# A two-layer relational graph network: the first quad of layer 1 is built in 42 slots instead of 28

## The edit

It edits one list. The 48 tiles of the first quad are dealt to 42 slots (46 less 4), not to 28 (32 less 4). The dense units of the first quad begin at slot 50, not 36, and those of the last quad at slot 226, not 222. The stretches between are one or two slots shorter; the last keeps its 14. The stretches end at slot 240 of 245, where they ended at 236.

```diff
-    LENGTHS = [32, 27, 24, 22, 21, 20, 18, 18, 18, 18, 14]
+    LENGTHS = [46, 25, 23, 21, 20, 19, 17, 17, 17, 17, 14]
```

## What the kernel has to compute

```python
def _rgcn_layer(x, W, self_w, b, src, dst, edge_type, num_nodes):
    xW = jnp.einsum('ni,rio->rno', x, W)
    msg = xW[edge_type, src]
    agg = jax.ops.segment_sum(msg, dst, num_segments=num_nodes)
    return agg + x @ self_w + b
h = jax.nn.relu(_rgcn_layer(x, W1, self_w1, b1, src, dst, edge_type, N_NODES))
out = _rgcn_layer(h, W2, self_w2, b2, src, dst, edge_type, N_NODES)
x = _layernorm(x + out, axis=-1)
```

## Where the time went without the edit

| | before |
|---|---|
| median of 3 runs (lowest, highest) | 1250.63 us (1245.0, 1250.95) |
| the profiled execution, its span | 1250.26 us, 1248.5 us |
| PE busy | 1140.0 us (91%) |
| PE weight load busy | 1022.3 us (82%) |
| VectorE busy | 516.5 us (41%) |
| ScalarE busy | 340.9 us (27%) |
| GpSimd busy | 892.3 us (71%), of it 910 gathers |
| mean granted TensorE clock | 0.955; 1.00 from 0 to 90 us, 0.94 to 0.95 from 120 to 270 us |

### Profiler output for the unedited kernel

The page is one execution under the profiler, slowest core; times in us unless marked ns, Lnnn a source line. Parts: engine busy times, 40 slices in busy tenths (PEclk is TensorE's granted clock), DMA queues, the critical chain, the costliest instruction groups (busy, mean ns, idle before and its releaser), DMA issues. The chain is left out here.

```text
span 1248.5 us, 27541 instructions
## 1 busy us (share of the span) xinstructions
PE 1140.0 (91%) x8448; PEld 1022.3 (82%) x8449; DVE 516.5 (41%) x1466; ACT 340.9 (27%) x438; POOL 892.3 (71%) x936
## 2 busy tenths in 40 slices
PE   3888899998989999998986899989898999999998
PEld 3467788888979999997873789889897999998787
DVE  7875555544333333334324423233233333434432
ACT  4220111111454544322213500000014444432323
POOL 7567677777677777777736677777777777776775
PEclk9999999999979999998987989999997999999898
DMA  4454444444434444444325554555433444443444
GB/s 121 116 188 133 125 130 133 150 139 143 130 110 118 125 114 129 121 117 120 115 59 164 167 167 148 158 169 169 145 105 109 128 120 122 129 119 115 116 119 133
DMA packets 78437, 163.59 MB, mean 131 GB/s; under 512 B 16519, under 2 KB 48869, under 8 KB 78364
## 3 DMA queue, kind: packets, MB, share of 16 engines
q0 software_dynamic: 43680, 119.33, 33.4%
q1 hardware_dynamic: 34684, 43.27, 10.8%
HBM read 147.59 MB, written 14.95 MB: 130 GB/s over the span
## 5 line engine op out<-in xcount | busy, mean ns | idle before, releaser
L464 POOL DMA_INDIRECT rows<-in_x_dram,src_now x465 | 450.3, 968 | 176.1 <-issue 109.6
L464 POOL DMA_INDIRECT rows<-hidden,src_now x445 | 424.5, 954 | 151.3 <-issue 102.7
L1080 DVE TENSOR_TENSOR sums<-sums,bank 128x192 f32 x678 | 239.1, 353 | 555.2 <-PE bank L628 233.8
L599 PE MATMUL bank<-weights,packed 128*125 128x256 f32 x1216 | 304.5, 389 | 0.2
L673 PE MATMUL bank<-sums 128*128 128x192 f16 x2760 | 274.6, 250 | 9.3 <-DVE sums L1140 9.3
L628 PE MATMUL bank<-onehot,rows 128*128 128x96 f32 x1880 | 258.5, 286 | 17.8 <-DMA rows<-hidden,src_now 7.0
L615 PEld LDWEIGHTS bank<-onehot,rows 128*128 128x128 f32 x1760 | 241.8, 200 | 37.9 <-issue 18.2
L673 PEld LDWEIGHTS bank<-sums 128*128 128x128 bf16 x2760 | 241.6, 101 | 37.0 <-issue 14.1
L628 PEld LDWEIGHTS bank<-onehot,rows 128*128 128x128 f32 x1880 | 242.2, 202 | 26.8 <-issue 21.8
L615 PE MATMUL bank<-onehot,rows 128*128 128x96 f32 x1760 | 245.1, 283 | 19.0 <-DVE onehot L1073 6.6
L599 PEld LDWEIGHTS bank<-weights,packed 128*125 128x125 f32 x1216 | 218.2, 192 | 25.2 <-issue 0.6
(11 more groups left out here) (106 smaller groups left out, 376.9 us busy)
## 6 DMA issues: line engine op xcount, KB each, us to landing
quad_dram<-sums SPq DMA_DIRECT2D x40, 240.0 KB, 2.3
sums<-quad_dram SPq DMA_DIRECT2D x10, 960.0 KB, 5.6
rows<-in_x_dram,src_now POOLq DMA_INDIRECT x465
rows<-hidden,src_now POOLq DMA_INDIRECT x445
weights<-in_L_gnn_W_dram SPq DMA_DIRECT2D x16, 256.0 KB
own<-in_x_dram SPq DMA_DIRECT2D x20, 125.0 KB
hidden<-result SPq DMA_DIRECT2D x20, 125.0 KB
own<-hidden SPq DMA_DIRECT2D x20, 125.0 KB
```

The costliest lines, as they stand in the source:

```text
L464: return pool.indirect_dma_start(out=rows[:, buf, :], out_offset=None, in_=table, in_offset=bass.IndirectOffsetOnAxis(ap=index, axis=0))
L599: mm = pe.matmul(ps_out[:, :], packed[:, h, r, :], weights[:, r, h, :], start=(h, r) == parts[0], stop=False)
L1080: return dve.tensor_tensor(part, part, to, ALU.add)
```

## A guess before measuring

The prediction took GpSimd's gathers, 1.25 us a slot, to set the end of layer 1's mixed part. From 1250.6 us it took 13 us of early waits and added 7 us for later slots: about 1244 us, range 1234 to 1254 us.

## On the chip

Slower: a run takes 0.61% more time than it did.

The changed kernel takes 1255.16 us (median of 11 runs, 1253.2 to 1260.98) and the kernel before, beside it, 1247.47 us (11 runs, 1244.88 to 1252.46). The ratio is 1.0061, 95% interval 1.0045 to 1.0077: it is slower, by 7.7 us in the medians. Timed again on another occasion the same kernel had 1.0082 (1.0058 to 1.0105). The forecast was 1244 us, so it missed its range and its direction.

A forecast was written before the change was run, and what follows sets the result against it.

The forecast's parts named there:

- The gathers as the bound: Mixed part of layer 1: gathers on GpSimd, 1.25 us a slot unless TensorE holds a row buffer, set the end.
- I expect 13 of the 17 us to go: 27 to 103 us: of GpSimd's waits for TensorE, 17 us beyond issue, thinner builds in the first slots remove 13.
- The split stays where it is and holds the rest: First quad's stretch: the split of x, left in its slots, keeps what remains of the 17 us after 13 go.
- That is 7 us: Later slots: the same dense work in 17 slots for 18 costs about 0.04 us a slot more, over some 187 slots.
- Clearing after the last dense product: End of layer 1's mixed part: clearing starts four slots later and should still end before the loop wants it.
- The way to slower that was named: Split and VectorE hold the first stretch, 4 us saved, some 13 us paid later: 1259 us; slower by over 0.5% 0.13.

## Looking back

### Why the prediction was wrong

The main cause of the outcome: in the mixed part of layer 1, the 245 slots ahead of the loop, TensorE's own time, its work plus its waits for VectorE, sets the pace, and the change left its work as it was and made its waits 6.2 us longer (31.9 to 38.1 us). The kernel became 7.7 us slower, ratio 1.0061 (1.0045 to 1.0077). In five kernels with the same work the time followed the waits, against the kernel before: 3.9 us fewer waits and 4.1 us faster (x split in every third slot), 2.2 fewer and 1.7 faster (the changed kernel with x split in every fourth slot), 0.6 fewer and 2.1 faster (only the last dense product late), 2.0 more and 1.1 slower (the changed kernel with the last dense product back in its place), 6.2 more and 7.6 slower (the change; 7.6 from the ratio). The second to fourth of these times cannot be told from no change. A sixth kernel, with 6.6 us of dense matmuls left out, showed the work's side of it.

**The gathers as the bound: wrong, and the step that failed first.** The prediction counted as gain 13 us of what GpSimd waited for TensorE at the start, and took it that gathers at 1.25 us a slot set the end. But GpSimd waits for TensorE whenever TensorE is behind, and a gather made earlier is worth something only if TensorE can use it. In the kernel before, the gathers from 150 to 240 already took 1.32 us each (119.1 us for 90), not 1.25. With 80 of the 1200 dense matmuls of layer 1 left out of the changed kernel, 6.6 us of work, it ran at a ratio of 1.0035 (1.0017 to 1.0053) to the kernel before, where it had 1.0061 and 1.0082: the stretches thick with dense products answer to TensorE's work. The early lead itself was no gain. When gather 150 started, 7.1 us ahead, TensorE had been busy for 11.6 us less than in the kernel before (169.1 for 180.7 us) and had waited 4.4 us more: the lead was work not yet done, and smaller than that work. The prediction had the rows for it, 2.53 us of matmuls without a gap for two slots, and used them only for what was moved.

**"I expect 13 of the 17 us to go": 3.6 us went.** Gather 40 started at 78.5 us for 82.1. The prediction held the builds for what slows the first quad, the products that make its matrix of counts out of 48 tiles. What keeps TensorE waiting there is above all the hand-over of the split of x into bf16 parts: each piece goes from TensorE to ScalarE to VectorE, and the next one waits for it on TensorE, every second slot. With builds spread thinner TensorE arrived at that wait sooner and stood there longer, 7.8 us for 5.9 us, and also waited more for the builds' step operands, which VectorE makes between its other work (9.2 us for 6.0 us). When the pieces came every fourth slot in the same changed kernel, the split's waits were gone, gather 40 started at 67.3 us (11.2 us earlier, 6.8 of it by fewer waits and 4.4 by work put off), and the kernel took 1244.3 us, ratio 0.9986 (0.9971 to 1.0001). In the kernel before, with the pieces every third slot, 3.7 us were won (ratio 0.9967, 0.9947 to 0.9987) without any other change of the slots. "The split stays where it is and holds the rest" named the right obstacle, and gave it 4 of 17 us instead of most.

**"That is 7 us" for the later slots: too small.** In the first trace of the changed kernel the gathers were 7.1 us ahead at gather 150 and the loop started 4.2 us late, so 11.3 us were given back; in the second trace they were 2.8 us ahead and the loop 9.6 us late, 12.4 us. Of the 11.3 us, 9.2 are work that had been put off (130.5 us busy with 1201 matmuls, for 121.3 us with 1121) and 1.9 are waits; in the second trace 10.5 and 2.0. So the term for the work, 7 us, was too small by 2.2 and 3.5 us in the two traces, and the sum had no term for TensorE's waits for VectorE at the start of nearly every stretch. In the whole mixed part nine builds waited 17.7 us for their spot operand (one of the two that VectorE makes for a build), about 2 us each, against eight and 15.8 us. Where these waits come from is seen in VectorE's timeline. After the last dense product of a quad it adds the quad (1.44 us for four), then a group product, and only then makes the spot operand (0.68 us) that the first build of the next stretch needs. In the changed kernel around 265 us that build starts at 267.62 us, after 1.78 us of waiting:

```profile
264.50 1.44 DVE L1140 TENSOR_TENSOR sums<-sums,bank 128x96 f32 x4 [0.59 <-PE bank L673]
266.18 0.35 DVE L1080 TENSOR_TENSOR sums<-sums,bank 128x192 f32 x1 [0.24 <-DVE sums L1140]
266.45 0.68 DVE L1096 TENSOR_TENSOR sums<-bank,sums 128x512 bf16<-128x512 f32 x1
267.05 0.46 DVE L1108 TENSOR_SCALAR sums<-sums 128x960 bf16<-128x960 f16 x1
```

An operand that is wanted soon does not pass the additions ahead of it. The Trainium skill, "TensorE: Matmul & The Clock Gate", section "Architectural detail: the array is 16× 32×32, not 1× 128×128", calls the queue of VectorE strictly first-in, first-out. The rows agree: the operand is made at 266.45 us, behind the additions that began at 264.50.

**Clearing after the last dense product: right.** The clearing of the sums behind the last dense product ended at 364.2 us in the changed kernel, ahead of the loop's first one-hots at 365.8 us, and VectorE was idle for 2.10 us before these in both kernels. Putting the last dense product four slots later in the kernel before, with its 40 units spread over 15 slots, cost nothing (ratio 0.9983, 0.9962 to 1.0004).

**The way to slower that was named: near the outcome, for half of the right reason.** That the split and VectorE hold the first stretch, so that "only 4 us are saved", while the moved TensorE work, "some 13 us, is paid in full", is close in its numbers to what happened (3.6 us ahead at gather 40, 11 us given back behind gather 150), and the chance given to slower was 0.13. Of its mechanism the first half was right. The second took the moved work as a cost of its own, but this work was missing early by as much as it came back late (301.97 us busy before and 299.60 us in the changed kernel, from 27 us to the loop). What was in fact added was waiting.

**What stays open.** Two things. First, moving the last dense product back to slot 232 with the long first stretch kept brought the time to a ratio of 1.0009 (0.9991 to 1.0026). The early waits were unchanged, and 5.5 us of the later ones (4.3 for the spot operand, 1.2 for a product buffer) went, with 1.6 us of small ones new. That it is the place of the stretches' starts among the groups of two tiles which makes these waits longer or shorter is a reading of the schedule and was not tested. Second, the slowdown of 7.7 to 10 us is 1 to 4 us more than the added waits. The granted clock may hold this rest: two traces of the same changed kernel, with the same waits, reached the loop 5.4 us apart, at 0.97 and 0.95 from 90 to 340 us, with TensorE busy for 299.6 and 305.0 us for the same work. The drops of the clock stand behind waits (last section), so added waits may cost more than their own length. No run isolates it.

### What to carry to other kernels

Before counting the wait of an engine that feeds another one as a gain, add up what the fed engine has to do in the whole part. If its work and its own waits fill the part, only fewer waits or less work there count, and a lead of the feeder is given back. Ask of a lead whether the fed engine has done as much work by then: here it was 11.6 us short. Thinning the work around a fixed chain of hand-overs does not shorten the chain; it bares the waits. Spread the hand-overs instead, here from every second to every third or fourth slot. The Trainium skill, "Perfetto Trace Analysis", section "Optimization Strategy", gives the way to look: take the engine that one optimizes for, find the gaps between its slices, and see what blocks each. The runs here agree: 3.9 us fewer gaps went with 3.7 us in the medians, 6.2 us more with 7.7 us.

### What the runs showed of the hardware

The granted clock of TensorE, which is at its upper level of 2.4 GHz for most of the mixed part, drops for short times in the dense stretches, and not at the same places in two executions of one kernel: the same 250 us had 0.97 and 0.95 granted, with TensorE busy for 228.2 and 229.2 us of it and 2056 and 2028 matmuls done. Where TensorE sets the pace this is worth 5 us of 1250, as much as many a change.

Between 90 and 345 us these drops to the lower level of 1.2 GHz, 6 in the trace of the kernel before, 5 and 8 in the two traces of the changed one, all lie at or just behind a wait of TensorE for VectorE, of 1.7 to 2.6 us. Not every such wait has one: at the same wait of 2.51 us, which ended at 163.2 us in one trace of the changed kernel and at 165.3 us in the other, the clock stayed at 1.00 in the first and was 0.57 from 166 to 170 us in the second. TensorE did 39 matmuls in these 4 us in the first trace and 24 in the second.
